# Masking by multiplication in the first attention, and two copies moved from VectorE to ScalarE

## The diff under test

The diff does five things. In the first attention the bias product and the product with `later_k` go, as do the `floor` on the maximum, the exponential `e0` and the two `mix` operations. VectorE instead multiplies the scores of each half by a matrix of zeros and ones and writes them to SBUF, and maximum and subtraction then read from there. The copy of the values into `v1` (formerly L939) and the copy of the turned outputs into `oT` (formerly L950) move from VectorE to ScalarE in attentions 0 and 1, the first behind the queries' copies and the second between the two copies of the turned probabilities. Attention 3 keeps both on VectorE. The matrix `kept` is made once from the mask constant.

```diff
+        kept = constant("causal")
...
+                dve.wait_ge(S["const_ready"], 1)
+                dve.tensor_scalar(kept, kept, 0.0, None, ALU.is_equal).then_inc(S["group_ready"], 1)
+                dve.wait_ge(S["group_ready"], 3)
...
-                for g in (2 * pair, 2 * pair + 1):
-                    pe.matmul(ps[:, g, :], ident_b[:, :], bc(additive[:, :], 4, 1), start=True, stop=True)
+                if a > 0:
+                    for g in (2 * pair, 2 * pair + 1):
+                        pe.matmul(ps[:, g, :], ident_b[:, :], bc(additive[:, :], 4, 1), start=True, stop=True)
...
-                                         kT[rows, s, j // 2 % KEY_TILES[a], :], start=False, stop=True, skip_group_check=True)
+                                         kT[rows, s, j // 2 % KEY_TILES[a], :], start=(a == 0 and j == 0), stop=True,
+                                         skip_group_check=True)
...
-                if a == 0:
-
-                    wait(pe, S["x_added"], b)
-                    if b != NB - 2:
-                        pe.wait_ge(S["xT_ready"], b + 3 - (b == NB - 1))
-                    last = pe.matmul(ps[:, 4, 0:H * (HD + 1)], later_k[:, :], v1[:, s, :, 0:HD + 1],
-                                     start=True, stop=True)
...
+            def copy_values(copy, b, o):
+                act.wait_ge(S["v_done"], N(b) + 2)
+                wait(act, S["o_done"], N(b))
+                copy(v1[:, o, :, 0:HD], bc(ps[:, 6, 0:HD], H, 1) if a == 1
+                     else ps[:, 6, 0:D].rearrange("p (h d) -> p h d", d=HD)).then_inc(S["v_ready"], 1)
+
+            def copy_out(copy, b, o):
+                act.wait_ge(S["oT_done"], N(b))
+                wait(act, S["y_done"], N(b) - 2)
+                copy(oT[:, o, :, :], ps[:, 7, 0:D].rearrange("p (k n) -> p k n", k=KT)).then_inc(S["oT_ready"], 1)
...
-                    if a == 0:
-                        wait(act, S["on_ready"], b - 1)
-                        act.activation(e0[:, s, :].rearrange("q (t g p) -> q g t p", t=2, g=4),
-                                       nm[:, s, :].rearrange("q (g t p) -> q g t p", t=2, g=4), ACT.Exp, scale=-SCALE)\
-                           .then_inc(S["e0_ready"], 1)
...
-                if exists(b):
-                    wait(act, S["o_done"], N(b))
-                    for half in range(2):
+                    if a < 2:
+                        copy_values(act.copy, b, o)
+                for half in range(2):
+                    if exists(b):
+                        wait(act, S["o_done"], N(b))
                         act.wait_ge(S["t_done"], 2 * M(b) + half + 1)
                         act.copy(probsT[:, half * 8 * P:(half + 1) * 8 * P],
                                  ps[:, 2 * half:2 * half + 2, :].rearrange("p g n -> p (g n)")).then_inc(S["pT_ready"], 1)
+                    if a < 2 and half == 0 and exists(b - 1):
+                        copy_out(act.copy, b, o)
...
+                        if a == 0:
+
+                            dve.tensor_tensor(cols, scores, bc(kept, 8, 1), ALU.mult).then_inc(S["masked"], 1)
+                            dve.wait_ge(S["masked"], n)
+                            scores = cols
                         dve.tensor_reduce(most, scores, AX.X, ALU.max).then_inc(S["max_done"], 1)
                         dve.wait_ge(S["max_done"], n)
-                        if a == 0:
-                            dve.tensor_scalar(most, most, floor[:, :], None, ALU.max).then_inc(S["nm_ready"], 1)
-                            dve.wait_ge(S["nm_ready"], 2 * b + half + 1)
-                        dve.tensor_tensor(exps[:, half * 8 * P:(half + 1) * 8 * P].rearrange("p (i n) -> p i n", n=P),
-                                          scores, bc(most, P, 2), ALU.subtract).then_inc(S["less_ready"], 1)
+                        dve.tensor_tensor(cols, scores, bc(most, P, 2), ALU.subtract).then_inc(S["less_ready"], 1)
...
-                    dve.wait_ge(S["v_done"], N(b) + 2)
-                    wait(dve, S["o_done"], N(b))
-                    dve.tensor_copy(v1[:, o, :, 0:HD], bc(ps[:, 6, 0:HD], H, 1) if a == 1
-                                    else ps[:, 6, 0:D].rearrange("p (h d) -> p h d", d=HD)).then_inc(S["v_ready"], 1)
+                    if a == 3:
+                        dve.wait_ge(S["v_done"], N(b) + 2)
+                        wait(dve, S["o_done"], N(b))
+                        dve.tensor_copy(v1[:, o, :, 0:HD], ps[:, 6, 0:D].rearrange("p (h d) -> p h d", d=HD))\
+                           .then_inc(S["v_ready"], 1)
...
-                if a == 0:
-                    dve.wait_ge(S["e0_ready"], b + 1)
-                    dve.tensor_tensor(mix[:, :, :], ps[:, 4, 0:H * (HD + 1)].rearrange("p (h d) -> p h d", d=HD + 1),
-                                      bc(e0[:, s, :], HD + 1, 2), ALU.mult).then_inc(S["mix_ready"], 1)
-                    dve.wait_ge(S["mix_ready"], 2 * b + 1)
-                    dve.tensor_tensor(mix[:, :, :], heads, mix[:, :, :], ALU.add).then_inc(S["mix_ready"], 1)
-                    dve.wait_ge(S["mix_ready"], 2 * b + 2)
-                    heads = mix[:, :, :]
```

More of the change, by code:

```diff
@@ L106, in constant @@
             return const[:, a:b]
-        ident, later_k, block8, place16, parity, floor, iota10, ones, eps_t = [
-            constant(n) for n in ("ident", "later_k", "block8", "place16", "parity", "floor", "iota10", "ones", "eps_t")]
+        ident, block8, place16, parity, iota10, ones, eps_t = [
+            constant(n) for n in ("ident", "block8", "place16", "parity", "iota10", "ones", "eps_t")]
+        kept = constant("causal")
         EARLY = 5
@@ L189, in scope @@
                 return [sb(*t, stack=stack) for t in tensors]
-        (xn, xcT, qm, kT, probs, on, oT, nm, e0, rec, mix, headT, mix2, mix3,
+        (xn, xcT, qm, kT, probs, on, oT, nm, rec, headT, mix2, mix3,
          t_xn, t_tokens, t_bn6, t_mv, t_veps, t_rstd) = scope(
@@ L195, in flamingo_program @@
             ("probs", [P, 2, H * P]), ("on", [P, 2, D]), ("oT", [P, 2, KT, P]),
-            ("nm", [P, 2, H]), ("e0", [P, 2, H]),
-            ("rec", [P, 2, H]), ("mix", [P, H, HD + 1]),
+            ("nm", [P, 2, H]), ("rec", [P, 2, H]),
             ("headT", [P, 4 * P]), ("mix2", [P, D]), ("mix3", [P, D]),
@@ L234, in flamingo_program @@
             bn_done mv_ready veps_ready rstd_ready xn_ready bias_added x_added
-            xT_done xT_ready qk_done v_done q_ready k_ready v_ready s_done max_done nm_ready hi_ready nm_hl_ready
-            less_ready ex_ready t_done pT_ready hT_ready h_turned p_ready e0_ready o_done rec_ready mix_ready on_ready oT_done oT_ready
+            xT_done xT_ready qk_done v_done q_ready k_ready v_ready s_done masked max_done hi_ready nm_hl_ready
+            less_ready ex_ready t_done pT_ready hT_ready h_turned p_ready o_done rec_ready on_ready oT_done oT_ready
             y_done qp_done qu_ready qd_ready qd_high_ready qn_done qz_ready qT_ready q2_clear sT_ready mx_ready mx_done top_ready
@@ L913, in step @@
                 if exists(b):
-                    if a == 0:
-                        wait(dve, S["e0_ready"], b - 1)
                     wait(dve, S["t_done"], 2 * M(b))
@@ L919, in step @@
                         n = 2 * M(b) + half + 1
+                        cols = exps[:, half * 8 * P:(half + 1) * 8 * P].rearrange("p (i n) -> p i n", n=P)
                         scores = ps[:, 2 * half:2 * half + 2, :].rearrange("p g (j n) -> p (g j) n", n=P)
@@ L947, in step @@
                 if exists(b - 1):
[L948 to L951, removed]
+                    if a == 3:
+                        dve.wait_ge(S["oT_done"], N(b))
+                        wait(dve, S["y_done"], N(b) - 2)
+                        dve.tensor_copy(oT[:, o, :, :], ps[:, 7, 0:D].rearrange("p (k n) -> p k n", k=KT))\
+                           .then_inc(S["oT_ready"], 1)
                     dve.wait_ge(S["y_done"], N(b))
```

## What the kernel has to compute

```python
def _L0_xattn_ref(x1, x2, x2_mask, Wq, Wk, Wv, Wo, bo):
    ...
    dots = jnp.einsum('bhqd,bhkd->bhqk', q, k) / jnp.sqrt(jnp.asarray(HD, x1.dtype))
    dots = dots * x2_mask[:, None, None, :]
    causal = jnp.tril(jnp.ones((s1, s2), dtype=dots.dtype))
    dots = dots * causal
    attn = jax.nn.softmax(dots, axis=-1)
    out = jnp.einsum('bhqk,bhkd->bhqd', attn, v)
    y = out.transpose(0, 2, 1, 3).reshape(b, s1, d)
    return y @ Wo.T + bo
...
def _L1_xattn_ref(Q, K, V, w_q, w_k, w_v, w_o):
    ...
    scores = jnp.where(causal[None, None], -jnp.inf, scores)
    weights = jax.nn.softmax(scores, axis=-1)
    attn = jnp.einsum('bhnm,bmd->bnhd', weights, v).reshape(b, n, D_MODEL)
    return attn @ w_o
```

## The kernel as it stood

| what | value |
|---|---|
| time, median of 3 runs | 783.99 us (783.51 to 786.56) |
| the profiled execution: its time; span of its slowest core | 786.67 us; 784.4 us |
| busy in the span: PE, PEld, DVE, ACT, POOL | 83%, 59%, 52%, 35%, 30% |
| 80 to 120 us (first attention), of 40.00 us: PE, DVE, ACT busy; granted clock | 37.31, 32.65, 20.43 us; 1.00 |
| 180 to 220 us (second attention), of 40.00 us: PE, DVE, ACT busy; granted clock | 37.92, 31.94, 20.91 us; 1.00 |
| 120 to 160 us: PE busy; granted clock of each half | 32.21 us; 0.80, 0.52 |
| one exponential of half the heads, L843 ACT 128x1024 | 1057 ns |
| product with `later_k`, L766 PE, all of the stage | 16 matmuls, 5.8 us |
| product of the mask bias, L737 PE, in 20 to 270 us | 62 matmuls, 404 ns each |

### Its profile

The page is one execution under the profiler, slowest core; times in us unless marked ns, Lnnn a source line. Parts: engine busy times, 40 slices in busy tenths (PEclk is TensorE's granted clock), DMA queues, the critical chain, the costliest instruction groups (busy, mean ns, idle before and its releaser), DMA issues.

```text
span 784.4 us, 16078 instructions; the slowest of 8 cores (772.8 to 784.4 us)
## 1 busy us (share of the span) xinstructions
PE 647.3 (83%) x6474; PEld 462.4 (59%) x6474; DVE 407.2 (52%) x949; ACT 276.5 (35%) x517; POOL 234.7 (30%) x339
## 2 busy tenths in 40 slices
PE   3999996898986999899999766999975995656565
PEld 2777775687864567777777455678754542222223
DVE  2588874478884211677777487477664141111112
ACT  1253543245542323454554222365552221111110
POOL 2136446313853211333434023001111532111111
PEclk9699998599995999999999989699996697576667
DMA  8950000000020000000000087000003899999981
GB/s 253 331 175 2 1 2 1 0 2 1 2 109 0 1 0 1 1 3 3 3 3 2 3 268 268 1 1 2 2 1 111 278 323 347 348 349 347 337 317 60
DMA packets 11608, 83.47 MB, mean 106 GB/s; under 512 B 3328, under 2 KB 4608, under 8 KB 6784
## 3 DMA queue, kind: packets, MB, share of 16 engines
q1 hardware_dynamic: 7952, 80.88, 30.3%
q0 software_dynamic: 2560, 1.06, 0.5%
q10 hardware_dynamic: 1024, 0.53, 0.2%
HBM read 79.82 MB, written 1.05 MB: 103 GB/s over the span
## 4 chain that ended last, share of the span: by engine, by line
PE 53%; DMA 17%; issue 11%; DVE 8%; ACT 7%; POOL 3%; SPq 0%; DVEq 0%; POOLq 0%; ACTq 0%
DMA weights_early<-in_experts 9%; DMA expert_slot<-in_experts 6%; PE ps L741 5%; PE ps L697 5%; PE ps L1065 4%; PE ps L1623 4%; PE ps L1634 4%; PE ps L749 3%; PE ps L737 2%; PE ps L759 2%; PE ps L1093 2%; ACT wide L1186 2%; PE ps L784 2%; PE ps L1011 2%; PE ps L1855 2%
## 5 line engine op out<-in xcount | busy, mean ns | idle before, releaser
L300 POOL TENSOR_TENSOR veps<-mv,const 128x1 f32<-128x1 f32 x56 | 12.6, 224 | 223.0 <-DVE mv L295 215.6
L923 DVE TENSOR_REDUCE nm<-ps 128x8 f32<-128x1024 f32 x48 | 58.6, 1220 | 33.1 <-PE ps L741 32.7
L1937 DVE COPY o_part<-ps 128x256 f32<-128x256 f32 x32 | 13.6, 425 | 117.2 <-PE ps L1855 111.9
L1804 POOL DMA_DIRECT2D o_all<-o_part x64 | 32.1, 506 | 121.6 <-DVE o_part L1937 121.6
L741 PEld LDWEIGHTS ps<-kT,qm 32*128 32x128 f32 x768 | 51.4, 203 | 22.5 <-issue 22.5
L741 PE MATMUL ps<-kT,qm 32*128 32x128 f32 x768 | 61.2, 302 | 0.0
L928 DVE TENSOR_TENSOR probs<-ps,nm 128x1024 f32<-128x1024 f32 x48 | 58.8, 1225 | 1.6
L749 PE MATMUL ps<-const,probs 128*128 128x128 f32 x384 | 54.2, 290 | 3.3 <-ACT probs L843 3.2
L843 ACT ACTIVATE probs<-probs 128x1024 f32<-128x1024 f32 x48 | 49.6, 1057 | 11.6 <-DVE probs L928 11.4
L749 PEld LDWEIGHTS ps<-const,probs 128*128 128x128 f32 x384 | 47.6, 151 | 6.8 <-ACT probs L843 5.2
L893 ACT COPY probs<-ps 128x1024 f32<-128x1024 f32 x48 | 47.6, 1030 | 9.1 <-PE ps L749 8.9
(11 more groups left out here) (262 smaller groups left out, 1441.4 us busy)
## 6 DMA issues: line engine op xcount, KB each, us to landing
weights_early<-in_experts SPq DMA_DIRECT2D x12, 2048.0 KB, 27.5
expert_slot<-in_experts SPq DMA_DIRECT2D x8, 2048.0 KB, 41.4
wide<-in_experts SPq DMA_DIRECT2D x3, 2048.0 KB, 32.9
weights_mid<-in_experts SPq DMA_DIRECT2D x3, 2048.0 KB, 35.8
after_slot<-in_experts SPq DMA_DIRECT2D x3, 2048.0 KB, 39.4
groups_slot<-in_experts SPq DMA_DIRECT2D x3, 2048.0 KB, 42.9
weights_early<-in_weights SPq DMA_DIRECT2D x1, 2377.5 KB, 28.1
weights_early<-in_weights SPq DMA_DIRECT2D x1, 2180.0 KB, 19.9
```

The source lines that it names most:

```text
L923: dve.tensor_reduce(most, scores, AX.X, ALU.max).then_inc(S["max_done"], 1)
L1804: eng.dma_start(o_all[CT * t + e:CT * t + e + 1, :, :], o_part[CT * t:CT * t + NB, i:i + 1, :])\
```

## On the chip

The edit cost 4.5% of the run time.

The changed kernel took 823.12 us (median; 785.12 us for the kernel before beside it): a ratio of 1.0453, 95% interval 1.0377 to 1.0528, so about 36 us slower by the ratio. A second measurement gave 820.21 us and a ratio of 1.0439 (1.0401 to 1.0477). In some executions the cores of one die ran at a lower granted clock and took longer; the medians count these executions and the ratios do not. The forecast had the direction, and its 807 us and its upper end of 816 us were too low.

A forecast was written before the change was run, and what follows sets the result against it. The prediction took TensorE to bound both attentions, with longer waits outweighing its removed work: some 11 us lost in the first attention and some 12 us in the second, together 23 us, giving 807 us, range 794 to 816.

The forecast's parts named there:

- 1.7 us of products a step: First attention: bias matmuls (two pairs, 0.59 us a pair) and later-key products (5.8 us over the stage) leave TensorE.
- a chain of ScalarE copies ahead of the output projection: Second attention: keys, values, half the probabilities, outputs end at 185.13 against 183.46; 1.67 us a step, some 12 us.
- 1.5 us a step, some 11 us over seven steps: First attention: output projection slips 1.96 us a step, less about 0.5 given back by the removed bias.
- The forecast's chain: First attention: second half's exponential ends at 110.30, then ScalarE's copies until 112.90; the projection had begun at 110.94.
- the 0.5 us given back: First attention: the bias gone ahead of the next scores returns about 0.5 us a step on TensorE.
- could add: Whole kernel: a lower granted clock under more TensorE idle could add to the 23 us loss; no size given.
- the forecast's 7.4 us: First attention: three VectorE passes of about 1.23 us per half, from 101.86 until the second half leaves at 109.24.

## Looking back

### Why the forecast had the direction and not the size

The main cause of the measured outcome: the change takes work off a TensorE that was busy nearly all the time, but puts more work on VectorE and ScalarE between two instructions of TensorE, which works in order. In the first attention VectorE's longer masking passes hold back the ternary addition, and TensorE's projection of the values waits for that addition, 12.3 us over the stage instead of 1.6. Behind these waits its granted clock falls, so the work after the wait takes longer too. In the second attention the output projection waits for ScalarE's copy of the outputs. Either half of the change is slower by itself: the copies on ScalarE alone gave 802.09 us, a ratio of 1.0205, the masking alone 798.01 us, 1.0192, both together 1.0453 and 1.0439.

Stage times below run from the first to the last residual addition of an attention, on the median of the eight cores where no other core is named.

**Right: less TensorE work does not help.** The forecast counted 1.7 us of products a step that leave the first attention (its own terms, twice 0.59 and 5.8 over eight steps, come to 1.9), and said that the longer waits outweigh them. With the masking alone, this work gone, the kernel took 798.01 us, 1.0192 times the kernel before, and the first attention 109.5 us instead of 97.0.

**Right: the second attention.** The forecast was 12 us from a chain of ScalarE copies ahead of the output projection. The stage lost 11.0 us (81.4 to 92.4 us). The trace shows the projection idle for 1.25 us until the copy of the outputs. With that copy moved ahead of the probabilities, still on ScalarE, the stage took 83.8 us.

**Wrong: the size of the first attention.** The step that failed is "1.5 us a step, some 11 us over seven steps". The stage lost 16.4 us (97.0 to 113.4) and 19.9 us between the slowest cores. The forecast's chain holds two parts. The copies push the output projection back by 0.78 us a step (queries' copy at 109.12, then 0.83 + 0.37 + 1.03 + 0.37, against 110.94), 5.5 us over seven steps; with the copies alone the stage lost 4.4 us. The masking pushes the queries' copy back by 1.18 us, less the 0.5 us given back, 4.8 us over seven steps; with the masking alone the stage lost 12.5 us. So the masking's term was the one that was too small, and it was so by two things.

- A wait that it did not count. The forecast followed the passes of VectorE only into the exponential. Behind the same passes stands the ternary addition, and TensorE's projection of the values waits for it: four times in the stage, 4.43 us at the longest. With the addition moved between the halves the stage took 108.8 us, 4.6 us less.
- The clock. The forecast named it as something that "could add" and gave it nothing in the sum. The granted clock of this stage fell from 0.94 to 0.83; with the copies alone it stayed at 0.94, with the masking alone it was 0.86. With products that nobody reads in TensorE's idle time it was 0.94 again, and the stage took 107.4 us, 6.0 us less in spite of 21.7 us of added work in it.

These two returns come from separate kernels and act on the same idle time; they are not to be added, and how much of the loss they explain together was not measured. In one step the failed link can be seen: the passes of VectorE took the forecast's 7.4 us, but the forecast let ScalarE's copies begin as soon as its exponential and the queries were done; in the trace ScalarE first idles 1.39 us for the turning of the first half, which had slipped by the unseen wait and ran at the half clock (1.91 us instead of 1.04). That is nearly all of the 1.41 us by which the output projection came later than forecast.

**Missed: the way over between the attentions, and the start.** The forecast gave them nothing. On the slowest core the way over went from 28.8 to 34.1 us with the clock at 0.67 instead of 0.72; on six of the eight cores it stayed within 0.6 us of the median before, 28.9 us. The kernel's time is that of the slowest core, which had both this stretch and the longest first attention. That accounts for 5.3 of its 35.9 us. Why the low clock lasted longer on just those cores is open. Ahead of the first addition the median core took 46.2 us instead of 43.3, the slowest core no longer than before.

**Right: the rest.** All after the second attention took 531.7 us on the slowest core, 531.4 before, so nothing was given back later and nothing more lost.

### What to carry to other kernels

Where an engine works in order and is nearly always busy, removing its work is worth little if the change lengthens what other engines do between two of its instructions: follow every instruction that stands behind the lengthened work on its engine, not only the one that the change is about, and ask which other engine waits for it. A small copy moved to a less busy engine costs what stands ahead of it in that engine's order; moved one place forward here, it gave back 8.7 of the 11.0 us that the second attention had lost. And idle time of TensorE has a second price in the clock, here some 6 us of a stage of 113.4 us, which belongs in the sum.

### What the runs showed of the hardware

The fall of the clock can be watched in the first attention of the changed kernel, in stretches of 1 and 2 us (stretch, its length, busy us of PE, PEld, DVE, ACT, POOL, granted clock, DMA share, GB/s):

```profile
54.00:56.00 2.00, 0.41 (x4) 0.17 (x2) 1.97 (x2) 0.00 (x0) 0.99 (x2) 1.00 0.00 0
56.00:58.00 2.00, 1.14 (x8) 0.90 (x9) 0.75 (x3) 1.81 (x4) 0.00 (x0) 1.00 0.00 0
58.00:60.00 2.00, 0.91 (x5) 0.66 (x4) 0.42 (x1) 2.00 (x4) 0.00 (x0) 0.71 0.00 0
60.00:62.00 2.00, 2.00 (x8) 1.23 (x6) 0.41 (x2) 0.34 (x1) 0.00 (x0) 0.50 0.00 0
...
70.00:72.00 2.00, 2.00 (x32) 1.51 (x34) 1.79 (x2) 0.37 (x1) 1.21 (x2) 0.50 0.00 0
72.00:74.00 2.00, 2.00 (x24) 1.52 (x16) 1.97 (x3) 1.32 (x2) 0.00 (x0) 0.88 0.00 0
...
106.00:108.00 2.00, 0.00 (x0) 0.00 (x0) 1.93 (x3) 0.32 (x1) 0.88 (x2) 1.00 0.00 0
...
109.00:110.00 1.00, 0.63 (x3) 0.61 (x4) 0.85 (x3) 1.00 (x2) 0.00 (x0) 1.00 0.00 0
110.00:111.00 1.00, 1.00 (x5) 0.72 (x4) 0.27 (x1) 0.87 (x3) 0.00 (x0) 0.51 0.00 0
```

From 54 to 60 us TensorE was busy for 2.46 of 6.00 us, and the clock fell from 1.00 to 0.50, that is from 2.4 to 1.2 GHz. It was then busy without a break, and the clock rose again only between 72 and 74 us. In a later step TensorE stood still for 4.43 us until 109.37 us with the clock still at 1.00, and the clock was at 0.51 from 110 to 111 us, when it was busy again: the price fell on the work behind the wait. The Trainium skill, "TensorE: Matmul & The Clock Gate", section "Part 1: The HAM clock gate", says that the half clock is the default and that activity lifts it; the trace agrees in the two levels and in the fall behind stretches with little work (0.50 at 60 us). In the kernel before, where TensorE was busy for 19.22 us of the 20 from 54 to 74 us, the clock was at 1.00 throughout.

The masking alone made the way over to the second attention shorter, 24.3 us instead of 28.9 on the median core, with its clock at 0.93 instead of 0.71. So the low-clock spell that the kernel before has in this stretch is gone on the median core of a kernel that is slower as a whole; what moved it was not tested. Cores of one run differ in this: with the copies alone one core spent 96.6 us in the second attention at 0.84, while others spent 90.6 us at 0.90.

A pass of VectorE over half the scores cost the same from SBUF as from PSUM: the subtraction took 1225 ns on average before, from PSUM, and 1.23 us after, from SBUF, in the step of the first attention at 107.65 us. The Trainium skill, "VectorE: DVE Perf Modes", section "The perf-mode tier table (the rule you actually need)", gives no faster mode for float32 operations of two tensors in either memory; this trace agrees, at 1.23 us.
